# A routed expert layer: the second layer's weights move from a resident table into the record that is loaded per block

## The chip, the cores and the metric

The kernel runs on one core of one Trainium2 chip. The metric is the time of one execution on the device, in microseconds (us). Three executions of the kernel before took 617.39, 623.59 and 632.64 us, with a median of 623.59.

## The reference

The input x has 16 batches of 512 tokens with 128 features. Each batch has its own scales, shifts and gates, from a small matmul of `silu(c)`. The work then has two halves.

```python
h = layernorm(x) * (1 + ca) + sa
x = x + ga * attention(h)          # a decaying recurrence over 512 tokens, two heads
h = layernorm(x) * (1 + cb) + sb
x = x + gb * experts(h)
# experts(h), 8 experts, the 2 best of each token:
logits = einsum('th,eh->te', h, router_w)
topk_logits, topk_idx = top_k(logits, 2);  probs = softmax(topk_logits)
hmid = gelu(einsum('th,efh->etf', h, w1) + b1)      # 128 -> 256
y    = einsum('etf,ehf->eth', hmid, w2) + b2        # 256 -> 128
out  = the two chosen y, weighted with probs and added
```

All of it is in float32. The expert biases b1 and b2 are not zero in the inputs that are used.

## The kernel before

**First stage.** The kernel goes through the 16 batches in a pipeline written out by hand. It computes attention, the residual and the router. A token's two experts form one of 28 pairs (a lower and an upper expert). Each token's row of 388 floats (normalised activations, residual, gate, two weights, its number) is scattered by GpSimd into a region in DRAM that belongs to its pair, so that tokens of a pair lie together.

Meanwhile the weights are prepared. TensorE turns w1 and w2; ScalarE copies them out of PSUM (`copy_weights`). The first layer's turned weights go to `w1b[partition, expert, SIDE]`, where SIDE is F = 256 floats of weights and 2 of bias. The second layer's turned weights go to `w2t[partition, expert, half, 128]`, which stays in SBUF. For each pair, SyncE's queue (SP) stores two sides of `w1b` as one record of `records` in DRAM (`store_record`, 56 DMAs in all). A record has RECORD = 2 x SIDE = 516 floats per partition.

**Expert stage.** VectorE builds a table of up to 91 blocks of 128 tokens, which says where each block's rows start, which pair it has, and the two experts of that pair. Then 91 blocks run in a pipeline over all engines. Which work of which block an engine does is set by the order of its own program and by semaphores:

- SP (lines 370 to 386), for block i: the registers of four blocks are loaded when i is divisible by 4 (lines 373 and 375); in the first blocks a blank is written behind the tokens of some pair (`make_blank`, line 361); the rows of block i are loaded into `blk` (line 382), after the output of block i-8 is stored; the record of the block's pair is loaded into `rec` (line 384), one of four buffers, after the gelu of block i-4 is done.
- TensorE, in its iteration i: `turn_block(i+3)` (line 565), `first_layer(i+2)` (line 572, which waits for the record of block i+2), `second_layer(i)` (line 581). Each of the layers is four float32 matmuls, which the profile shows as eight. Every four iterations it loads registers with the block's two experts (lines 593 and 595) and reads `w2t` at the address that they give.
- ScalarE: the copy of the turned block (line 720) and the gelu with bias (line 727).
- VectorE: output bias, weighting, residual (lines 1038 to 1060); it has register loads of its own for the bias rows (lines 1068 and 1070).
- GpSimd: the gate (line 1198) and the store of the output by an indirect DMA (line 1203).

`rec_loaded`, `g_ready`, `y_made` and `stored` are the semaphores that count records loaded, gelus done (four per block), second layers done (one per block) and outputs stored. `wait(engine, semaphore, value)` at line 24 issues a wait if the value is over zero. `column(j)` gives the place of a first-layer matrix in the record: side j // 2, half j % 2.

Of the kernel before, what the change touches and what calls it, by code (L numbers as in the profile page):

```python
# [10 lines left out]
ENGINE = mybir.EngineType  # L11

P = 128
# [4 lines left out]
HALVES = 2  # L18


def wait(engine, semaphore, value):

    if value > 0:
        engine.wait_ge(semaphore, value)


def adaln_retention_moe(nc, x, w_write, w_read, decay, log_alpha, router_w, w1, b1, w2, b2, c, wmod, out):
# [3 lines left out]
    E, F = b1.shape  # L31
# [13 lines left out]
    BLOCKS = (TOKENS - NP) // P + NP  # L45
# [2 lines left out]

    H2, X1, GATE, PA, PB, TOKEN, ROW = 0, P, 2 * P, 3 * P, 3 * P + 1, 3 * P + 2, 3 * P + 4

    SIDE = F + HALVES
    RECORD = 2 * SIDE

    region = nc.dram_tensor("region", [DUMP + P, ROW], F32, kind="Internal").ap()
# [3 lines left out]
    with ExitStack() as ctx:  # L58
        def sb(name, shape, dt=F32):
            return ctx.enter_context(nc.sbuf_tensor(name, shape, dt))  # L60

        def psum(name, shape):
            return ctx.enter_context(nc.psum_tensor(name, shape, F32))

        def sem(name):
            return ctx.enter_context(nc.semaphore(name))
# [46 lines left out]
        w1_raw = sb("w1_raw", [P, EH, P])  # L113
        w2_raw = sb("w2_raw", [P, E, F])
        w1b = sb("w1b", [P, E, SIDE])
        w2t = sb("w2t", [P, E, HALVES, P])
        b2_rows = sb("b2_rows", [P, E, P])

        XR, RR = 4, 4
# [40 lines left out]
        table_u = sb("table_u", [32, P], U32)  # L160
# [3 lines left out]
        BR, CR, OR = 8, 4, 4  # L164
        blk = sb("blk", [P, BR, ROW])
        rec = sb("rec", [P, CR, RECORD])
        ht = sb("ht", [P, 2, P])
        g = sb("g", [P, 2, 4, P])
# [5 lines left out]
        bank = [psum(f"bank{i}", [P, T]) for i in range(8)]  # L174
# [87 lines left out]
        g_ready = sem("g_ready")  # L262
        y_made = sem("y_made")
# [25 lines left out]
        def three(i):  # L289
            return i if 0 <= i < B else None  # L290

        def column(j):
            return j // 2 * SIDE + j % 2 * P

        def bias(j):
            return j // 2 * SIDE + F + j % 2

        with nc.Block() as block:
            @block.sync
            def _(sp):  # L300
# [11 lines left out]
                def store_record(p):  # L312
                    for side, e in enumerate(PAIRS[p]):
                        sp.dma_start(records[p, :, side * SIDE:(side + 1) * SIDE], w1b[:, e, :]).then_inc(records_stored, 16)

# [39 lines left out]
                for p in range(0, NP, 4):  # L355
                    _, values = nc.values_load_multi_w_load_instructions(  # L356
                        blanks_u[0:1, p:p + 4], engines=(ENGINE.SP,), min_val=0, max_val=DUMP)
                    ahead += values

                def make_blank(p):  # L360
                    sp.dma_start(region[bass.ds(ahead[p], P), :], blank[:]).then_inc(blanked[p % 4], 16)
# [8 lines left out]
                for i in range(BLOCKS):  # L370
                    if i % 4 == 0:
                        n = min(4, BLOCKS - i)
                        _, at = nc.values_load_multi_w_load_instructions(
                            table_u[0:1, i:i + n], engines=(ENGINE.SP,), min_val=0, max_val=DUMP)
                        _, which = nc.values_load_multi_w_load_instructions(
                            table_u[1:2, i:i + n], engines=(ENGINE.SP,), min_val=0, max_val=NP - 1)
                    if i < NP:
                        sp.wait_ge(blanked[i % 4], 16 * (i // 4 + 1))
                        if i + 4 < NP:
                            make_blank(i + 4)  # L380
                    wait(sp, stored[(i - BR) % OR], 16 * ((i - BR) // OR + 1) if i >= BR else 0)
                    sp.dma_start(blk[:, i % BR, :], region[bass.ds(at[i % 4], P), :]).then_inc(blk_loaded[i % BR], 16)
                    wait(sp, g_ready, 4 * (i - CR + 1))
                    sp.dma_start(rec[:, i % CR, :],
                                 records[bass.ds(which[i % 4], 1), :, :].rearrange("a p r -> p (a r)")
                                 ).then_inc(rec_loaded[i % CR], 16)
# [4 lines left out]
            def _(pe):  # L391
                mm, turn = nc.tensor.matmul, nc.tensor.transpose
# [130 lines left out]
                for j in range(NM):  # L523
                    last = mm(bank[4][:, j * B:(j + 1) * B], wmod_sb[:, j * P:(j + 1) * P], silu_ct[:],
                              start=True, stop=True)
# [9 lines left out]
                for s in range(B + 2):  # L535
                    a, b, e = three(s), three(s - 1), three(s - 2)
# [25 lines left out]
                def turn_block(i):  # L562
                    pe.wait_ge(blk_loaded[i % BR], 16 * (i // BR + 1))
                    wait(pe, ht_ready, i - 1)
                    turn(bank[7 * (i % 2)][:, 0:P], blk[:, i % BR, H2:H2 + P], ident[:]).then_inc(blk_turned, 1)  # L565

                def first_layer(i):
                    pe.wait_ge(ht_ready, i + 1)
                    pe.wait_ge(rec_loaded[i % CR], 16 * (i // CR + 1))
                    wait(pe, g_ready, 4 * (i - 1))  # L570
                    for j in range(4):
                        last = mm(bank[1 + i % 2][:, j * P:(j + 1) * P], rec[:, i % CR, column(j):column(j) + P],  # L572
                                  ht[:, i % 2, :], start=True, stop=True)
                    last.then_inc(mid_made, 1)

                def second_layer(i, pair):
                    wait(pe, y_step, 2 * (i - 1))
                    for j in range(4):
                        pe.wait_ge(g_ready, 4 * i + j + 1)
                        w = w2t[:, bass.ds(pair[j // 2], 1), j % 2, :].rearrange("p a d -> p (a d)")  # L580
                        last = mm(bank[3 + i % 2][:, (j // 2) * P:(j // 2 + 1) * P], g[:, i % 2, j, :], w,  # L581
                                  start=(j % 2 == 0), stop=(j % 2 == 1))
                    last.then_inc(y_made, 1)

# [3 lines left out]
                    if i < 2:  # L588
                        first_layer(i)
                for i in range(BLOCKS):  # L590
                    if i % 4 == 0:
                        n = min(4, BLOCKS - i)
                        _, lower = nc.values_load_multi_w_load_instructions(
                            table_u[2:3, i:i + n], engines=(ENGINE.PE,), min_val=0, max_val=E - 1)
                        _, upper = nc.values_load_multi_w_load_instructions(
                            table_u[3:4, i:i + n], engines=(ENGINE.PE,), min_val=0, max_val=E - 1)
                    if i + 3 < BLOCKS:
                        turn_block(i + 3)
                    if i + 2 < BLOCKS:
                        first_layer(i + 2)  # L600
                    second_layer(i, (lower[i % 4], upper[i % 4]))

            @block.scalar
            def _(act):
# [67 lines left out]
                def copy_weights(q):  # L672
                    act.wait_ge(weights_turned, q + 1)
                    if q < 4:
                        dst, src = w1b[:, 2 * q:2 * q + 2, 0:F], bank[6 + q % 2][:].rearrange("p (e f) -> p e f", f=F)
                    else:
                        dst, src = w2t[:, 2 * q - 8:2 * q - 6, :, :].rearrange("p e a d -> p (e a d)"), bank[6 + q % 2][:]
                    activation(dst, src, ACT.Copy).then_inc(weights_copied, 1)  # L678

                act.wait_ge(s_c, 16)  # L680
# [14 lines left out]
                for s in range(B + 2):  # L695
                    a, b, e = three(s), three(s - 1), three(s - 2)
# [43 lines left out]
            def _(dve):  # L740
# [324 lines left out]
                for i in range(-1, BLOCKS + 1):  # L1065
                    if i % 4 == 3 and i + 1 < BLOCKS:
                        n = min(4, BLOCKS - i - 1)
                        _, lower = nc.values_load_multi_w_load_instructions(
                            table_u[2:3, i + 1:i + 1 + n], engines=(ENGINE.DVE,), min_val=0, max_val=E - 1)
                        _, upper = nc.values_load_multi_w_load_instructions(  # L1070
                            table_u[3:4, i + 1:i + 1 + n], engines=(ENGINE.DVE,), min_val=0, max_val=E - 1)
                        pairs = list(zip(lower, upper))
                    later, now = 0 <= i + 1 < BLOCKS, 0 <= i < BLOCKS
                    if later:
                        bias_lower(i + 1, pairs[(i + 1) % 4][0])
                    if now:
                        add_lower(i)
                    if later:
                        bias_upper(i + 1, pairs[(i + 1) % 4][1])
                    if now:  # L1080
                        add_upper(i)
                    if i >= 1:
                        finish(i - 1)
# [151 lines left out]
```

## Time and profile before

| what | value |
|---|---|
| median of three runs | 623.59 us |
| the profiled execution | 625.54 us |
| its span, first to last instruction | 623.7 us |
| mean granted TensorE clock | 0.85 of full speed |
| PE / PE weight load | 432.1 us (69%) / 398.1 us (64%) |
| DVE / ACT / POOL | 307.4 us (49%) / 246.2 us (39%) / 268.3 us (43%) |
| DMA | 85.60 MB, mean 137 GB/s |
| chain that ended last, largest shares | issue 39%, DMA 22%, POOL 17% |

The names of engines in the profile are PE (TensorE matmul), PEld (its weight load), DVE (VectorE), ACT (ScalarE), POOL (GpSimd) and SP (SyncE). A "q" behind a name means the engine's sequencer, which waits, loads registers and issues DMAs. Busy shares are averages over both stages. The chain is followed back from the last instruction, at each step to what released it; "issue" is time in which the profile shows nothing that was waited for. The first stage ends and the table is made near 329 us, where the loads of the first blocks leave; the rest is the expert stage.

### The profile page before, as it was taken

The page shows a single profiled execution, that of the slowest core. Times are in us where ns is not written, and L with a number is a line of the kernel's source. Part 1 is how long each engine was busy: PE and PEld are TensorE (multiplying, and loading weights), DVE is VectorE, ACT ScalarE, POOL GpSimd, SP SyncE. Part 2 cuts the span into 40 slices and gives each one's busy share as a digit, 9 for nine tenths or more (in the row PEclk, how much of TensorE's full clock was granted, in tenths as well). Part 3 has the DMA queues.
Part 4 walks back from the last instruction along what each step waited for, and adds up shares of the span by engine and source line. Part 5 has one row for each costly group of instructions (what it writes and reads, how often), then busy time and mean ns, then how long its engine had stood idle before and what let it go on. Part 6 is the DMA issues. An engine that isn't in the chain of part 4 may idle for free.

```text
span 623.7 us, 12672 instructions
## 1 busy us (share of the span) xinstructions
PE 432.1 (69%) x3123; PEld 398.1 (64%) x3123; DVE 307.4 (49%) x1379; ACT 246.2 (39%) x736; POOL 268.3 (43%) x373
## 2 busy tenths in 40 slices
PE   6778788777777878777304766587677777677770
PEld 5567777766666767767303666577566767677670
DVE  5345665456665565544520544454455445445451
ACT  5644334344344344423202444354444435444440
POOL 4222554354445554433410444344545444544543
PEclk9988877677888787766655999998999889999996
DMA  4862133332244343221137777765566565666630
GB/s 141 216 123 62 56 115 107 120 111 68 92 112 115 114 120 114 95 69 51 65 115 221 207 220 231 211 195 172 169 175 187 171 183 171 177 181 174 173 90 1
DMA packets 66934, 85.60 MB, mean 137 GB/s; under 512 B 8367, under 2 KB 50691, under 8 KB 66864
## 3 DMA queue, kind: packets, MB, share of 16 engines
q1 hardware_dynamic: 59856, 67.85, 39.6%
q0 software_dynamic: 7008, 16.93, 7.5%
q8 instruction: 29, 0.48, 0.3%
q14 instruction: 41, 0.34, 0.2%
HBM read 54.66 MB, written 31.85 MB: 139 GB/s over the span
## 4 chain that ended last, share of the span: by engine, by line
issue 39%; DMA 22%; POOL 17%; PE 6%; SPq 6%; DVE 4%; ACT 2%; DVEq 2%; POOLq 1%
DMA blk<-region 11%; DMA out<-o_b,blk 9%; POOL region L1100 9%; POOL rstd L1090 3%; PE bank L572 3%; POOL rk_g L1107 2%; POOL mix_w L1115 2%; PE bank L581 2%; DMA x_in<-in_L_attn_out 1%; DVE u_b L1038 1%; PE bank L565 1%; SPq L356 1%; DVE y_b L1054 1%; ACT g L727 1%; SPq L339 1%
## 5 line engine op out<-in xcount | busy, mean ns | idle before, releaser
L1203 POOL DMA_INDIRECT out<-o_b,blk x91 | 91.6, 1006 | 41.6 <-issue 41.6
L572 PE MATMUL bank<-ht,rec 128*128 128x128 f32 x728 | 104.5, 290 | 3.0 <-ACT g L727 2.1
L727 ACT ACTIVATE g<-bank,rec 128x128 f32<-128x128 f32 x364 | 103.2, 374 | 3.5 <-PE bank L581 3.5
L581 PE MATMUL bank<-w2t,g 128*128 x728 | 100.8, 284 | 0.2 <-DVE y_b L1054 0.2
L572 PEld LDWEIGHTS bank<-ht,rec 128*128 128x128 f32 x728 | 94.6, 203 | 3.7 <-issue 2.3
L1100 POOL DMA_INDIRECT region<-rows,slots x64 | 64.6, 1010 | 74.5 <-DVE slots L857 62.6
L720 ACT ACTIVATE ht<-bank 128x128 f32<-128x128 f32 x91 | 25.2, 277 | 177.1 <-PE bank L565 177.1
L1198 POOL TENSOR_TENSOR f_b<-y_b,blk 128x128 f32<-128x128 f32 x91 | 41.0, 450 | 125.2 <-DVE y_b L1054 124.2
L581 PEld LDWEIGHTS bank<-w2t,g 128*128 128x128 f32 x728 | 93.3, 201 | 0.4 <-issue 0.4
L565 PE MATMUL bank<-ident,blk 128*128 128x128 f32 x91 | 28.9, 317 | 91.2 <-DMA blk<-region 68.4
L1038 DVE TENSOR_SCALAR u_b<-b_rows,blk 128x128 f32 x91 | 41.0, 451 | 76.4 <-issue 57.6
L565 PEld LDWEIGHTS bank<-ident,blk 128*128 128x128 f32 x91 | 13.3, 146 | 102.3 <-DMA blk<-region 62.8
L1090 POOL TENSOR_TENSOR rstd<-var_eps,minus_half 128x4 f32<-128x4 f32 x32 | 33.2, 1038 | 99.5 <-DVE var_eps L765 98.8
L1049 DVE SCALAR_TENSOR_TENSOR y_b<-bank,blk,u_b 128x128 f32<-128x128 f32 x91 | 31.7, 349 | 87.2 <-issue 55.7
L396 PE MATMUL bank<-ident,xhat 128*128 128x128 f32 x128 | 26.4, 341 | 58.6 <-ACT xhat L611 58.6
L396 PEld LDWEIGHTS bank<-ident,xhat 128*128 128x128 f32 x128 | 16.8, 168 | 65.0 <-ACT xhat L611 62.4
L457 PE MATMUL bank<-z,kept 128*128 128x128 f32 x256 | 52.7, 344 | 0.0
L457 PEld LDWEIGHTS bank<-z,kept 128*128 128x128 f32 x256 | 47.7, 261 | 0.0
L794 DVE TENSOR_TENSOR rows<-x_in,bank 128x512 f32<-128x512 f32 x16 | 11.0, 688 | 56.1 <-PE bank L457 56.1
L611 ACT ACTIVATE xhat<-rows,shift,rstd 128x128 f32<-128x128 f32 x64 | 26.3, 481 | 30.4 <-DVE shift L770 30.4
L631 ACT ACTIVATE z<-bank 128x512 f32<-128x512 f32 x32 | 19.0, 596 | 45.1 <-PE bank L414 45.1
L453 PE MATMUL bank<-mix_w,h_t 128*128 128x128 f32 x128 | 35.3, 372 | 0.7 <-ACT w2t L678 0.7
(173 smaller groups left out, 745.1 us busy)
## 6 DMA issues: line engine op xcount, KB each, us to landing
rec<-records SPq DMA_DIRECT2D x91, 258.0 KB, 3.2
blk<-region SPq DMA_DIRECT2D x91, 194.0 KB, 2.9
records<-w1b SPq DMA_DIRECT2D x56, 129.0 KB
region<-blank SPq DMA_DIRECT2D x29, 194.0 KB, 3.3
x_in<-in_L_attn_out SPq DMA_DIRECT2D x16, 256.0 KB, 8.5
rows<-gate_rows_dram SPq DMA_DIRECT2D x16, 256.0 KB, 8.3
w_raw<-in_L_ffn_w SPq DMA_DIRECT2D x8, 256.0 KB, 7.1
out<-o_b,blk POOLq DMA_INDIRECT x91, 2.6
```

What stands on the lines that cost most here:

```text
L396: last = turn(dst[:, i * P:(i + 1) * P], src[:, i * P:(i + 1) * P], ident[:])
L453: mm(dst, h_t[:, n % 2, i * P + 1:(i + 1) * P + 1], mix_w[:, n % 2, 2, :], start=True, stop=False)
L457: last = mm(dst, kept[:, h, cols], z[:, i, h * P:(h + 1) * P], start=False, stop=(h == H - 1))
L565: turn(bank[7 * (i % 2)][:, 0:P], blk[:, i % BR, H2:H2 + P], ident[:]).then_inc(blk_turned, 1)
L572: last = mm(bank[1 + i % 2][:, j * P:(j + 1) * P], rec[:, i % CR, column(j):column(j) + P], ht[:, i % 2, :], start=True, stop=True)
L581: last = mm(bank[3 + i % 2][:, (j // 2) * P:(j // 2 + 1) * P], g[:, i % 2, j, :], w, start=(j % 2 == 0), stop=(j % 2 == 1))
L727: activation(g[:, i % 2, j, :], bank[1 + i % 2][:, j * P:(j + 1) * P], ACT.Gelu, bias=rec[:, i % CR, bias(j):bias(j) + 1]).then_inc(g_read ...
L1038: ts(u_b[:, i % 2, :], of_pair(e), blk[:, i % BR, PA:PA + 1], None, ALU.mult).then_inc(u_ready, 1)
L1090: nc.gpsimd.tensor_tensor(rstd[:, which, :], var_eps[:, which, :], minus_half[:], ALU.pow).then_inc(ln_rstd[which], 1)
L1100: nc.gpsimd.indirect_dma_start(region, bass.IndirectOffsetOnAxis(slots[:, n % RR, i:i + 1], 0), row(n)[:, i, :], None).then_inc(scattered[ ...
L1198: nc.gpsimd.tensor_tensor(f_b[:, i % 2, :], y_b[:, i % 2, :], blk[:, i % BR, GATE:GATE + P], ALU.mult).then_inc(f_gated, 1)
L1203: nc.gpsimd.indirect_dma_start(out_rows, bass.IndirectOffsetOnAxis(blk[:, i % BR, TOKEN:TOKEN + 1].bitcast(U32), 0), o_b[:, i % OR, :], No ...
```

## The change

The record of a pair now holds the second layer's weights of both experts too: SIDE grows from 258 to 514 floats, and RECORD from 516 to 1028 floats per partition (4112 bytes). `w2t` goes, and `w1b` has its place for these weights. `second_layer` reads its weights from `rec`, so TensorE loads no registers in the block loop. Since `rec` is now read until the second layer is done, SP waits for `y_made` instead of `g_ready` before it loads the next record into a buffer. VectorE's register loads stay, as do those of SP.

```diff
-    SIDE = F + HALVES
+    SIDE = F + HALVES + F
...
-        w2t = sb("w2t", [P, E, HALVES, P])
...
-                    wait(sp, g_ready, 4 * (i - CR + 1))
+                    wait(sp, y_made, i - CR + 1)
                     sp.dma_start(rec[:, i % CR, :],
...
-                def second_layer(i, pair):
+                def second_layer(i):
                     wait(pe, y_step, 2 * (i - 1))
                     for j in range(4):
                         pe.wait_ge(g_ready, 4 * i + j + 1)
-                        w = w2t[:, bass.ds(pair[j // 2], 1), j % 2, :].rearrange("p a d -> p (a d)")
-                        last = mm(bank[3 + i % 2][:, (j // 2) * P:(j // 2 + 1) * P], g[:, i % 2, j, :], w,
+                        at = column(j) + F + HALVES
+                        last = mm(bank[3 + i % 2][:, (j // 2) * P:(j // 2 + 1) * P], g[:, i % 2, j, :], rec[:, i % CR, at:at + P],
                                   start=(j % 2 == 0), stop=(j % 2 == 1))
                     last.then_inc(y_made, 1)
...
-                    if i % 4 == 0:
-                        n = min(4, BLOCKS - i)
-                        _, lower = nc.values_load_multi_w_load_instructions(
-                            table_u[2:3, i:i + n], engines=(ENGINE.PE,), min_val=0, max_val=E - 1)
-                        _, upper = nc.values_load_multi_w_load_instructions(
-                            table_u[3:4, i:i + n], engines=(ENGINE.PE,), min_val=0, max_val=E - 1)
...
-                    second_layer(i, (lower[i % 4], upper[i % 4]))
+                    second_layer(i)
...
-                        dst, src = w2t[:, 2 * q - 8:2 * q - 6, :, :].rearrange("p e a d -> p (e a d)"), bank[6 + q % 2][:]
+                        dst, src = w1b[:, 2 * q - 8:2 * q - 6, F + HALVES:], bank[6 + q % 2][:].rearrange("p (e f) -> p e f", f=F)
```

## Rows read from the trace of the kernel before

**Rows 1.** Windows, L581: stretch, PE busy (matmuls), PEld, clock, DMA share, GB/s.
```profile
350.30:426.90 76.60, 25.36 (x192) 23.37 (x192) 1.00 0.71 208
426.90:599.80 172.90, 66.46 (x472) 61.58 (x472) 0.95 0.60 175
```

**Rows 2.** Waits of the engines from 350.3 to 599.8; us, times, longest.
```profile
PE bank L565 <- DMA blk<-region: 50.1, 38, 2.9
...
PE bank L565 <- issue: 20.4, 12, 1.9
```

**Rows 3.** SP's own waits in that stretch.
```profile
SPq L382 <- DMA out<-o_b,blk: 76.5, 40, 4.1
SPq L384 <- ACT g L727: 12.6, 18, 1.8
```

**Rows 4.** Chain of waits, 480 to 520: start, us, what.
```profile
479.75 2.73 DMA out<-o_b,blk
...
492.80 2.87 DMA out<-o_b,blk
...
495.82 2.40 DMA blk<-region
```

**Rows 5.** PE's register loads, line 593 (line 595 alike): ns min/median/max.
```profile
L593 PEldq FUSED_REGOPS  x84: 146/148/151, 350.0 to 603.3; - x84
```

**Rows 6.** Timeline, 499.5 to 506.6: start, us, engine, line.
```profile
499.55 0.34 SPq L382 DMA_DIRECT2D blk<-region  x1
...
501.11 0.33 SPq L384 DMA_DIRECT2D rec<-records  x1
...
502.93 1.06 PE L581 MATMUL bank<-w2t,g 128*128 x8
...
504.40 0.33 PE L565 MATMUL bank<-ident,blk 128*128 128x128 f32 x1 [0.41 <-DMA blk<-region]
...
505.47 1.06 PE L581 MATMUL bank<-w2t,g 128*128 x8
```

**Rows 7.** Window of the first stage.
```profile
20.00:325.00 305.00, 217.78 (x1522) 198.40 (x1518) 165.22 (x874) 114.83 (x258) 125.61 (x140) 0.77 0.36 101
```

**Rows 8.** Timeline, 510.4 to 515.
```profile
510.50 0.33 SPq L382 DMA_DIRECT2D blk<-region  x1
...
511.00 0.30 PE L565 MATMUL bank<-ident,blk 128*128 128x128 f32 x1 [1.90 <-issue]
...
511.02 0.33 SPq L384 DMA_DIRECT2D rec<-records  x1
...
512.79 1.91 PE L581 MATMUL bank<-w2t,g 128*128 x8
```

**Rows 9.** Landing of the rows issued at 511.54.
```profile
DMA to landing us min/median/max: 2.8/2.8/2.8
```

**Rows 10.** Timeline, 520.3 to 526.9.
```profile
520.47 0.33 SPq L384 DMA_DIRECT2D rec<-records  x1
...
523.69 0.33 SPq L382 DMA_DIRECT2D blk<-region  x1
...
526.19 0.33 PE L565 MATMUL bank<-ident,blk 128*128 128x128 f32 x1 [1.35 <-DMA blk<-region]
```

**Rows 11.** SP's timeline, 375.2 to 379.6.
```profile
375.30 0.36 SPq L384 DMA_DIRECT2D rec<-records  x1
...
379.20 0.34 SPq L382 DMA_DIRECT2D blk<-region  x1
```

**Rows 12.** PE's timeline, 381.9 to 382.3.
```profile
382.03 0.33 PE L565 MATMUL bank<-ident,blk 128*128 128x128 f32 x1 [0.76 <-DMA blk<-region]
```

**Rows 13.** Window of a slow clock.
```profile
511.30:514.70 3.40, 3.40 (x18) 3.40 (x17) 0.95 (x4) 1.31 (x5) 1.45 (x2) 0.50 0.85 227
```

**Rows 14.** Timeline of PE after a longer pause.
```profile
543.33 0.33 PE L565 MATMUL bank<-ident,blk 128*128 128x128 f32 x1 [2.89 <-DMA blk<-region]
...
544.40 1.06 PE L581 MATMUL bank<-w2t,g 128*128 x8
```

## The prediction

> **What bounds the kernel now.** I read the windows first, to split the launch into stages and to count blocks by the second layer's matmuls, eight a block: 24 blocks in 76.6 us (3.19 us each) while blank rows are still being written, then 59 in 172.9 us (2.93 each), at a granted clock of 0.95 and with the DMA engines busy 0.60 of the time, so neither is full [rows 1]. The waits say what is late: PE's turn of a block waits 50.1 us for the block's rows to land and 20.4 us for nothing that the profile shows [rows 2]; SP's issue of those rows waits 76.5 us for an old output to be stored, its issue of the record only 12.6 us, for the gelu [rows 3]. The chain shows the ring: an output store starts at 479.75 and the next one on the chain at 492.80, 13.05 us and four blocks later, with a row load behind each [rows 4]. So the kernel is a ring of latencies, and the record's load is hidden beside it.
>
> **What the change removes.** Every fourth block PE loses two table loads and eight checked register steps of 0.146 us [rows 5], the whole pause some 2 us and more. What of it is exposed is the turn's wait with no releaser, 20.4 us [rows 2]: 0 to -20 us. The address steps before the second layer go too; its eight matmuls take 1.06 us with them [rows 6], and they run while the first layer does: nothing.
>
> **What it adds in the first stage.** The 56 record stores grow from 129 KB (128 partitions x 258 floats) to 257 KB, 7.2 MB more. The DMA engines are busy 0.36 of that stage's 305 us [rows 7], and nothing waits for these stores before the blocks begin. I take 0; without that cover some 5 us. ACT's four copies only get another destination: 0.
>
> **What it adds in the blocks.** The record (two sides) is 514 KB, not 258, the rows of a block 194 KB, and SP issues record i only when the second layer of block i-4 is done, not its gelu. Queued behind that wait on SP are the rows of block i+1, the blank writes and SP's register loads.
>
> The permission moves far. Counted from the first, record 57 leaves SP at 501.11 and second layer 53 ends at 502.93 + 1.06 = 503.99 [rows 6]; record 60 leaves at 511.02 and second layer 56 ends at 512.79 + 1.91 = 514.70 [rows 8]: 2.9 and 3.7 us later, in blocks of 2.93.
>
> That closes a **new ring** of two blocks: second layer i-4 ends; SP issues record i and rows i+1; both land; PE turns i+1, does first layer i, then second layer i-2, whose end permits record i+2. Its links:
> - Permission to issue: 0.15 us (an output landed at 492.80 + 2.87 = 495.67, the rows it held back left at 495.82) [rows 4].
> - Record issue to rows i+1 usable. No row has a 514 KB record. Two rows and a record issued 0.5 us apart (646 KB, from 510.50) have the last landed 1.04 + 2.8 = 3.84 us after the first issue [rows 8, 9]; two of each (904 KB, from 499.55, the last at 501.11) release the turn at 504.40, after 4.85 us [rows 6]. The new pair has 708 KB, nearest the first: I take 4.05, with 4.85 as the upper end and as the lower 3.3, which the old record and the rows behind it took (511.02 to 514.34) [rows 8, 9].
> - Turn to the end of the second layer: 504.40 to 505.47 + 1.06 = 2.13 us [rows 6].
>
> Sum 6.33 us for two blocks. But every fourth block SP loads its registers between record i-1 and rows i: 520.47 to 523.69, 3.2 us where 0.52 is usual, and the rows, alone by then, release the turn at 526.19, 2.5 us later [rows 10]. That leg is 0.15 + 3.2 + 2.5 + 2.13 = 7.98. The legs alternate in one chain, as the loads always precede the rows of a block divisible by four: 14.3 us for four, **3.58 us per block**. The chain of the other parity has slack and joins on PE. For the 63 blocks from the 28th: 63 x (3.58 - 2.93) = +41 us.
>
> With blanks ahead of the rows, the ordinary leg carries 902 KB, so 4.85, in all 7.1; the register leg is 0.15 + 3.9 (375.30 to 379.20 [rows 11]) + 2.83 (to the turn at 382.03 [rows 12]) + 2.13 = 9.0. Four blocks take 16.1 us, 4.03 each: 24 x (4.03 - 3.19) = +20 us.
>
> In this ring PE has two iterations of about 2.1 us in each leg at most, so it stands idle near 4 us before the turn of a register leg. Its own register loads would have been hidden there: the removal counts for nothing, not -20. The old ring lies inside: the store that permits rows i is of block i-8, and lands some 4.5 us after a second layer that is two blocks earlier than the one that now permits the record.
>
> **The clock.** It is granted 1.00 and 0.95 in the two stretches [rows 1], but fell to 0.50 from 511.3 to 514.7 [rows 13], just after PE had been idle 1.90 us; turn and both layers then took 511.00 to 514.70, 3.70 us, not 2.13 [rows 8]. After a pause of 2.89 us it stayed up: the second layer took 1.06 [rows 14]. A pause of 4 us has no row. I take one slow iteration on the chain in three of every four groups of four blocks: 22 x 0.75 x 1.6 = +26 us; the ends are 0 and both legs slow always, +70.
>
> Sum: 0 + 41 + 20 + 26 = +87 on the profiled execution's 625.5 us (span 623.7): **713 us**. The median of the runs, 623.6, is 0.3% below it, which changes nothing here.
>
> The row of three transfers moved 646 KB in 3.84 us [rows 8, 9]. The Trainium skill (DMA: Bandwidth & Descriptors, Anatomy of one DMA) fits some 2.0 us fixed plus the bytes at 436 GB/s, for the GpSimd path: estimated by it those bytes take 3.5 us and the new pair 3.7, and the sum would be near 705. The trace stands above it, so the row is kept.
>
> **Rivals.**
> A, the forecast, 0.79: the new ring binds, 713. Its own range is 671 (landing 3.3 and no clock loss: 13.6 us for four blocks, 15.4 with blanks) to 765.
> B, the record stays hidden and PE's register loads were what mattered: 625.5 - 20 = 605, faster. For it: 20.4 us of turns behind them [rows 2]. Against: the permission comes about a block later and the load is longer than a block. 0.04.
> C, the wait stays hidden, but the bytes slow the rows in the old ring: 258 KB more cost 4.85 - 3.84 = 1.0 us per landing, once per ring of four blocks: 87 x 0.25 = +22, less 20: 627, within 2%. B and C hold if landing plus 0.15 + 2.13 us fits in two blocks of 2.93, so up to 3.6 us; 4.05 doesn't, even without the register leg. 0.06.
> D, TensorE at half clock after every wait, both legs slow: 17.5 us for four blocks (4.4), 19.3 with blanks (4.8): +91 + 39, so 755. For it: a pause before each leg and the fall at 511.3 [rows 8, 13]. Against: the pause of 2.89 us that cost nothing [rows 14]. 0.11. The Trainium skill (TensorE: Matmul & The Clock Gate, HAM oscillation) has it so: where the work between two DMA waits is shorter than the wait, each piece starts at the low clock.
>
> The range, 668 to 765, takes in A with its unknown landing, and D; it leaves out B, C and the sum of all upper ends. Faster by over 2% is B, 0.04; within 2% C, 0.06; slower the rest, 0.90. Two per cent is what a measurement of this kernel can tell.
>
> **What would show it.** SP's record issue waits for PE's second layer, 80 us or more in all, and its wait for stores is nearly gone; second layers end in pairs, with a wide gap once in four blocks, after SP's table loads; the record lands about 3.7 us after its issue; blocks are 3.6 to 4.0 us apart; the clock dips more often; the stage before 325 us is as it was. A short total wait at the record (B, C), or a longer first stage, would prove it wrong.

## The result, and the profile after

The changed kernel takes 724.6 us (median of 4 runs, 719.84 to 729.54) beside 627.2 us for the kernel before. The ratio is 1.168, with a 95% interval from 1.148 to 1.188: slower. Ratios leave out executions that ran in a slower state than the others of the same kernel, so they can differ from the quotient of the medians beside them, which is 1.155 here. The forecast was 713 us with a range from 668 to 765. In a later comparison on a chip of its own the changed kernel took 714.0 us, 1.137 times the kernel before (1.131 to 1.143). The two intervals do not overlap, so the loss is known as 14 to 17%. The profiled execution took 719.84 us, with a span of 718.1.

The windows of the second layer's matmuls (line 580 now), cut at the same blocks as [rows 1]; columns as there: stretch, PE busy (matmuls), PEld busy, clock, DMA share, GB/s.

```profile
352.80:460.00 107.20, 33.01 (x192) 31.12 (x192) 0.82 0.69 206
460.00:695.90 235.90, 73.11 (x472) 68.51 (x472) 0.89 0.64 193
```

The 24 blocks with blank writes take 107.2 us, not 76.6: 4.47 us each, not 3.19. The 59 after them take 235.9, not 172.9: 4.00 each, not 2.93. The two differences are 30.6 and 63.0 us, 93.6 together, and the span grew by 94.4. So the first stage has no share in the loss. TensorE's clock is lower than it was, 0.82 and 0.89 against 1.00 and 0.95. The DMA engines are at 0.64 of the time, hardly above their 0.60: they carry more and are still not full.

The waits of the same stretch, the engines' first and then SP's own (us in total, times, longest), which answer to [rows 2, 3]:

```profile
PE bank L564 <- DMA blk<-region: 131.6, 63, 5.5
...
SPq L383 <- PE bank L580: 186.0, 64, 6.2
```

PE waits 131.6 us for rows where it waited 50.1, and its wait for nothing visible (20.4) is gone with the register loads. SP no longer waits for a store at all. It waits 186 us at the record's issue, for the second layer. The timeline shows the new ring over four blocks; of PE and SP, the instructions on the chain (the cuts are marked):

```profile
514.16 1.27 PE L580 MATMUL bank<-rec,g 128*128 128x128 f32 x5
...
515.60 0.33 SPq L383 DMA_DIRECT2D rec<-records  x1
...
516.12 0.33 SPq L381 DMA_DIRECT2D blk<-region  x1
...
519.85 0.33 PE L564 MATMUL bank<-ident,blk 128*128 128x128 f32 x1 [1.49 <-DMA blk<-region]
520.02 1.06 PE L571 MATMUL bank<-ht,rec 128*128 128x128 f32 x8
...
520.92 1.06 PE L580 MATMUL bank<-rec,g 128*128 128x128 f32 x8
522.14 0.33 SPq L383 DMA_DIRECT2D rec<-records  x1
...
525.36 0.33 SPq L381 DMA_DIRECT2D blk<-region  x1
...
527.83 0.48 PE L564 MATMUL bank<-ident,blk 128*128 128x128 f32 x1 [3.05 <-DMA blk<-region]
528.10 1.92 PE L571 MATMUL bank<-ht,rec 128*128 128x128 f32 x8
...
529.80 1.69 PE L580 MATMUL bank<-rec,g 128*128 128x128 f32 x8
```

Read it as two legs. In the ordinary one, a second layer ends at 515.43; the record leaves at 515.60 and the rows at 516.12; they release the turn at 519.85, and that iteration's second layer ends at 521.98: 6.55 us. In the register leg, the record leaves at 522.14, 0.16 us after that. SP then loads its registers, and the rows leave only at 525.36, 3.22 us later. The turn starts at 527.83 after a pause of 3.05 us, and now both layers are slow, 1.92 and 1.69 us instead of 1.06. The second layer ends at 531.49, a leg of 9.51 us. The window over that iteration has the granted clock (the last three columns are clock, DMA share and GB/s):

```profile
528.00:531.80 3.80, 3.80 (x22) 3.80 (x23) 0.00 (x0) 1.47 (x6) 0.05 (x1) 0.59 0.44 170
```

Read off the same instructions for the records of that chain from the 30th to the 86th, 14 legs of each kind, the means in us are:

```
leg        end to record   record to rows   rows to turn   turn to end    sum
ordinary       0.20             0.54            4.03           2.38       7.15
register       0.17             3.22            2.46           2.94       8.79
```

Together they are 15.9 us for four blocks, and a quarter of that, 3.99, is the 4.00 us per block of the window.

### The profile page after: what moved, and what is told of

It is laid out like the page before. It is cut to its first block, busy times and chain, and to the rows that moved or that the text cites. A ratio compares the mean times of both kernels' runs of the same rounds, so it can differ in the third digit from the quotient of the medians.

```text
span 718.1 us, 11898 instructions
## 1 busy us (share of the span) xinstructions
PE 464.5 (65%) x3123; PEld 426.7 (59%) x3123; DVE 305.1 (42%) x1379; ACT 246.7 (34%) x736; POOL 268.2 (37%) x373
## 4 chain that ended last, share of the span: by engine, by line
issue 27%; DMA 23%; PE 19%; POOL 15%; SPq 12%; DVE 1%; ACT 1%; POOLq 0%; DVEq 0%
DMA blk<-region 21%; PE bank L571 8%; PE bank L580 8%; POOL region L1093 8%; SPq L372 3%; SPq L374 3%; POOL rstd L1083 3%; SPq L383 2%; PE bank L564 2%; POOL rk_g L1100 2%; POOL mix_w L1108 2%; DMA x_in<-in_L_attn_out 1%; SPq L355 1%; SPq L360 1%; SPq L338 1%
## 5 line engine op out<-in xcount | busy, mean ns | idle before, releaser
L564 PE MATMUL bank<-ident,blk 128*128 128x128 f32 x91 | 33.3, 366 | 154.5 <-DMA blk<-region 154.4
L571 PE MATMUL bank<-ht,rec 128*128 128x128 f32 x728 | 120.0, 319 | 2.5 <-DMA rec<-records 1.8
L580 PE MATMUL bank<-rec,g 128*128 128x128 f32 x728 | 116.5, 313 | 0.1
L571 PEld LDWEIGHTS bank<-ht,rec 128*128 128x128 f32 x728 | 111.1, 233 | 3.6 <-issue 2.9
L580 PEld LDWEIGHTS bank<-rec,g 128*128 128x128 f32 x728 | 109.4, 230 | 0.3 <-DVE y_b L1047 0.3
L395 PE MATMUL bank<-ident,xhat 128*128 128x128 f32 x128 | 24.6, 323 | 56.4 <-ACT xhat L604 56.4
```

What stands on the lines that cost most here:

```text
L395: last = turn(dst[:, i * P:(i + 1) * P], src[:, i * P:(i + 1) * P], ident[:])
```

## The experiments

All ratios below are to the kernel before, run on the same chip, with 95% intervals. Differences in us between two variants that ran on different chips are less certain: the medians of the kernel before lie between 627.8 and 632.5 us on these chips.

**The parts of the change alone.** First the permission alone, on the kernel before:

```diff
-                    wait(sp, g_ready, 4 * (i - CR + 1))
+                    wait(sp, y_made, i - CR + 1)
```

> The kernel before, with only the permission to load the record moved from the gelu to the second layer of block i-4; record 258 KB, register loads on TensorE kept. Theory of the new ring (second layer, record and rows, turn, first layer, second layer): the ordinary leg is 0.15 + 3.4 + 2.13 = 5.7 us, the register leg 8.0, so 3.4 us per block and 3.8 with blanks, and some 10 to 25 us for the clock: 665 to 690 us. Rival, the bytes are what made the changed kernel slow: within 2% of the kernel before, some 625.

Measured: 689.3 us, 1.098 (1.089 to 1.108). The one wait costs some 60 us without a byte more. Its trace has the ring in its windows: 100.5 us for 24 blocks (4.19 each, 3.8 were expected) and 207.0 for 59 (3.51 each, 3.4 expected). SP waits at the record:

```profile
355.30:455.80 100.50, 32.26 (x192) 30.55 (x192) 0.85 0.54 159
455.80:662.80 207.00, 65.53 (x472) 60.69 (x472) 0.97 0.50 147
...
SPq L384 <- PE bank L581: 155.3, 79, 5.9
```

The DMA engines are at 0.50 here, less than in [rows 1], in a kernel that is a tenth slower.

Then the bytes alone: the kernel before with a padded record. The padding is set to zero once, and nothing reads it.

```diff
-    SIDE = F + HALVES
+    SIDE = F + HALVES + F
...
                 nc.gpsimd.memset(blank[:], 0.0)
+                nc.gpsimd.memset(w1b[:, :, F + HALVES:], 0.0)
```

> The kernel before, with a record padded to 514 KB whose second half nobody reads; the permission stays at the gelu, the second layer reads the resident table. Theory of the new ring: without the late permission the old ring holds, and 258 KB more delay the rows by 1.0 us once per four blocks: 87 x 0.25 = +22, some 647 us. Rival, the bytes are what made the changed kernel slow: 700 us or more.

Measured: 647.4 us, 1.026 (1.015 to 1.037), so about 16 us. The permission and the bytes cost 60 and 16 us one by one; the changed kernel has lost 86 us in the later comparison, so most of its loss is in the permission.

Then TensorE's register loads, from both sides. Put back into the changed kernel:

```diff
                 for i in range(BLOCKS):
+                    if i % 4 == 0:
+                        n = min(4, BLOCKS - i)
+                        _, lower = nc.values_load_multi_w_load_instructions(
+                            table_u[2:3, i:i + n], engines=(ENGINE.PE,), min_val=0, max_val=E - 1)
+                        _, upper = nc.values_load_multi_w_load_instructions(
+                            table_u[3:4, i:i + n], engines=(ENGINE.PE,), min_val=0, max_val=E - 1)
```

> The changed kernel with TensorE's register loads put back every fourth block, their values unused. Theory of the new ring: they fall into TensorE's pause before the register leg's turn and cost nothing: the changed kernel's 725 us within 1%. Rival, the removal did bring its 20 us and the loss elsewhere was larger: 745 us.

Measured: 713.5 us, 1.132 (1.121 to 1.143). That lies below the changed kernel's first interval (1.148 to 1.188), so the changed kernel was run again:

> The changed kernel once more, unchanged, as the measure for its variants: the same with register loads put back on TensorE took 1.132 times the kernel before, with an interval of 1.121 to 1.143; the changed kernel 1.168, interval 1.148 to 1.188. If those register loads are hidden and neutral, this run is at 1.13 to 1.16. If they help by filling the pauses, it stays at 1.16 or above.

Measured: 714.0 us, 1.137 (1.131 to 1.143), the same as with the register loads. They are hidden in this ring, to within the per cent that stays open because the two were timed on different chips.

Taken out of the kernel before (the whole `if i % 4 == 0` group on TensorE goes, and `w = w2t[:, (i + j // 2) % E, j % 2, :]`, so that the second layer leaves out the choice of experts):

> The kernel before without TensorE's register loads: the second layer reads the resident weights of fixed experts, so the choice of experts in the second layer is left out; record and permission as before. If the 20.4 us of turns that waited for nothing in the profile are on the old ring: 605 us. If the ring's other members (output store, VectorE's own register loads) take it back: 618 to 627.

Measured: 615.3 us, 0.979 (0.968 to 0.990). It lies between the two expectations: some 13 us of the 20.4 come back (7 to 20 by the interval). What takes back the others was not tried.

**Cutting the new ring.** Eight record buffers in the changed kernel:

```diff
-        BR, CR, OR = 8, 4, 4
+        BR, CR, OR = 8, 8, 4
```

> The changed kernel with eight record buffers in place of four, so that the record of block i needs second layer i-8, not i-4. Theory of the new ring: it is cut, the old ring (block i-8 stored, rows i) holds again with the larger record's delay of the rows and without TensorE's register loads: 617 to 640 us. Rival, 31 MB more traffic sets the pace: 690 us or more.

Measured: 641.9 us, 1.015 (1.007 to 1.022), 2 us above the upper end that was expected. Some 70 us of the loss are gone with the same traffic. SP waits for stores again, as in the kernel before:

```profile
SPq L381 <- DMA out<-o_b,blk: 101.0, 49, 5.4
```

**The register leg.** SP loads the registers of four blocks before the wait that stands ahead of the last record before them:

```diff
+                def block_registers(first):
...
+                at, which = block_registers(0)
                 for i in range(BLOCKS):
-                    if i % 4 == 0:
...
                     sp.dma_start(blk[:, i % BR, :], region[bass.ds(at[i % 4], P), :]).then_inc(blk_loaded[i % BR], 16)
+                    mine = which[i % 4]
+                    if i % 4 == 3 and i + 1 < BLOCKS:
+                        at, which = block_registers(i + 1)
                     wait(sp, y_made, i - CR + 1)
```

> The changed kernel with SP's register loads of four blocks moved ahead of the wait for the permission of the record before them, where SP stands idle. Theory: the register leg (8.8 us in the changed kernel's trace) becomes an ordinary one (7.15), and its pause with the clock loss shrinks: 59 x 0.41 + 24 x 0.5 = -36 us, and up to 10 more: 675 to 690 us. Rival, the register loads only fill a wait for the transfers: 720 us as the changed kernel.

Measured: 683.1 us, 1.071 (1.062 to 1.080). That is 31 us below the 714.0 of the changed kernel by the medians and 41 by the two ratios; 36 were worked out from the legs.

**The order of rows and record.** The record of block i-1 is issued after the rows of block i:

```diff
-                for i in range(BLOCKS):
...
+                for i in range(BLOCKS + 1):
...
+                    if i:
+                        wait(sp, y_made, i - CR)
+                        sp.dma_start(rec[:, (i - 1) % CR, :],
...
```

> The changed kernel with the rows of block i+1 issued ahead of the record of block i, so that they no longer queue behind its permission; the record still waits for the second layer. Theory: a leg is then 0.17 + some 3.5 for the record alone + 2.1 = 5.8 us for two blocks, with the register loads partly in the way: 3.1 to 3.3 us per block, 645 to 670 us. Rival, the record's own landing is the length of the leg, whatever stands behind it: above 700 us.

Measured: 679.2 us, 1.071 (1.062 to 1.080), above the 645 to 670 that were expected. The direction held and the size did not. In its trace from 360 to 620 SP now waits at both places:

```profile
SPq L387 <- DMA out<-o_b,blk: 70.9, 30, 4.4
SPq L390 <- PE bank L589: 50.1, 46, 3.2
```

The record now queues behind the rows, and these behind the old ring's store: as these waits read, one queue in order couples the two rings either way. No further run tests that.

**The clock.** Five matmuls of the identity after each second layer of the changed kernel:

```diff
                     second_layer(i)
+                    for _ in range(5):
+                        mm(bank[5][:, 0:P], ident[:], ident[:], start=True, stop=True)
```

> The changed kernel with five matmuls of the identity into an unused bank after each second layer, which only keep TensorE at work in its pauses. Theory: the slow clock costs the ring about 1.06 us in four blocks (0.25 in the ordinary leg, 0.81 in the register leg), 23 us in all, and most of it comes back: 700 to 710 us. Rivals: the pause is too long for them to fill, no change (720 to 725); or they stand in the way of the turns, and it gets slower than 730.

Measured: 698.5 us, 1.107 (1.098 to 1.115): more work, and 16 us below 714.0 (19 by the two ratios). The windows of the second layer in its trace have the full clock:

```profile
358.00:453.60 95.60, 25.37 (x192) 23.38 (x192) 1.00 0.79 233
453.60:674.30 220.70, 62.36 (x472) 57.47 (x472) 1.00 0.68 208
```

3.98 us per block with blanks and 3.74 without, against the 4.03 and 3.58 that the prediction had before its clock term. The two stretches are 11.6 and 15.2 us shorter than in the first trace of the changed kernel, 27 together, of which the medians of later runs show 16.

**Both rings open.** Eight record buffers and sixteen for the rows, in the changed kernel and in the one before, and sixteen for the rows alone in the changed one:

```diff
-        BR, CR, OR = 8, 4, 4
+        BR, CR, OR = 16, 8, 4
```

> The changed kernel with eight record buffers and sixteen buffers for rows, so that neither ring is closed after a few blocks: rows i need the output of block i-16. Theory, all that bound either kernel was a ring of latencies: VectorE and TensorE then set the pace, near 2.7 us per block, 610 us. Rival, with 790 KB per block the DMA engines (busy 0.81 of the time at 3.07 us per block with eight record buffers alone) are the next bound: 625 to 640 us.

> The kernel before with eight record buffers and sixteen buffers for rows, small records and resident second-layer weights. Theory, its ring of store and rows is what bound it: near 2.7 us per block with TensorE's and VectorE's register loads, 600 to 612 us. Rival, register loads on three engines already set the pace: 620 to 630 us. If this is below the changed kernel with the same buffers, the larger record is a loss on its own.

> The changed kernel with sixteen buffers for rows and its four record buffers. Theory: the record's ring of two blocks stays closed, and the older ring, which this opens, lay inside it: 714 us within 1%, as the changed kernel. Rival, the sixteen buffers for rows were what brought 556 us: below 680.

Measured: 556.3 us, 0.884 (0.880 to 0.888), for the changed kernel; 575.8 us, 0.915 (0.911 to 0.919), for the one before; 715.3 us with four record buffers, 1.154 (1.133 to 1.174); the kernel before had a median of 627.9 there, which gives 1.139. Both open versions beat both kernels, and both beat what was expected of them. With four record buffers the buffers for rows bring nothing, as expected: that ring lay inside. Windows of the second layer, the changed kernel's two and then those of the one before:

```profile
348.00:405.40 57.40, 25.46 (x192) 23.36 (x192) 1.00 1.04 397
405.40:531.40 126.00, 63.87 (x472) 57.36 (x472) 1.00 0.98 358
```
```profile
350.80:410.30 59.50, 25.36 (x192) 23.37 (x192) 1.00 0.89 289
410.30:551.60 141.30, 62.34 (x472) 57.45 (x472) 1.00 0.68 204
```

2.14 us per block against 2.39, both at full clock. What separates them is in the waits from 360 to 540 of the one before, a line that the changed one doesn't have:

```profile
PE bank L565 <- issue: 34.2, 19, 2.5
```

The chain of the same kernel from 400 to 540 has TensorE alone in it, and such pauses:

```profile
by line: PE bank L572 37.7%; PE bank L581 37.5%; issue 18.4%; PE bank L565 6.6%
```

So TensorE's register loads are exposed once TensorE is the bound. That is what the change removes, and with both rings open the change gains 19.5 us. No run took the loads alone out of the open kernel, so that all of the gain is theirs is read from the trace and not tested. The larger record costs no more than that gain although it lands later, in the median 5.4 us after its issue and not 3.1, from 430 to 530 (the first line is the changed kernel's, the second that of the one before):

```profile
rec<-records SPq DMA_DIRECT2D x44, 514.0 KB, 5.4
```
```profile
rec<-records SPq DMA_DIRECT2D x42, 258.0 KB, 3.1
```

## Why the prediction was right, and where its terms were off

**The mechanism.** The new ring of two blocks, from second layer to record, rows, turn and second layer, is what binds. The permission alone cost some 60 us, more buffers for the record gave most of the loss back, and more for the rows alone gave none. The legs stand in the timeline as they were laid out, with SP's register loads in every second one. SP's wait at the record, 186.0 us, is above the 80 that were asked for, and the first stage did not grow.

**Permission to issue**: 0.15 us forecast, 0.17 to 0.20 measured.

**Record issue to the turn in the ordinary leg**: this term of the sum was too small. 4.05 us was taken, by the nearest row; the mean was 0.54 + 4.03 = 4.57, nearer to the upper end of 4.85. The mean hides two groups: nine of the 14 legs took 4.09 to 4.25 us, close to the row, and five took 4.97 to 5.69. What lengthens the five is not shown. The 0.5 us are some 7 to 8 us of the total in the late stretch.

**The landing of the pair.** Estimated by the Trainium skill (DMA: Bandwidth & Descriptors, Anatomy of one DMA) the pair would have landed in 3.7 us. The trace stands above it: none of the 14 legs took less than 4.09. The Trainium skill gives this fit per DMA, and for those that GpSimd issues.

**The register leg**: 3.2 us to the rows and 2.5 to the turn forecast, 3.22 and 2.46 measured. Turning it into an ordinary leg was worth 31 us by the medians, 41 by the ratios.

**The blocks with blanks**: 4.03 us forecast before the clock term, 3.98 with the clock held up; 4.33 with it, 4.47 measured.

**The clock**: +26 us forecast. The mean iteration took 2.94 us in the register leg and 2.38 in the ordinary one, not 2.13. That is 1.06 us for four blocks where 1.2 was taken, so about 23 us: this term was a little too large and hides a part of the one that was too small. One slow iteration in three of every four groups was assumed; 9 of the 14 register legs had one, and 3 of the 14 ordinary ones. Keeping TensorE busy took off 27 us in the traces and 16 in the medians. The pause before the turn of a register leg was put at near 4 us; it was 3.26 in the mean, 2.71 to 3.94 before the nine slow iterations and 2.68 to 3.63 before the five at full clock, so its length alone did not decide.

The Trainium skill (TensorE: Matmul & The Clock Gate, HAM oscillation) has each piece start at the low clock where the work between two DMA waits is shorter than the wait. The trace agrees at the turn of 527.83, where 2.13 us of work and a pause of 3.05 came before slow layers. It disagrees at the turn of 481.51, where 2.12 us of work and a pause of 3.20 came before layers at full clock:

```profile
481.51 0.33 PE L564 MATMUL bank<-ident,blk 128*128 128x128 f32 x1 [3.20 <-DMA blk<-region]
481.68 1.07 PE L571 MATMUL bank<-ht,rec 128*128 128x128 f32 x8
482.58 1.06 PE L580 MATMUL bank<-rec,g 128*128 128x128 f32 x8
```

So rival D, with every leg slow, was out: it had 17.5 us for four blocks, and the trace has 15.9.

**The removal of the register loads counted for nothing**: right for this ring (713.5 and 714.0 us). Rival B's 20 us were not to be had in full even in the kernel before (some 13 were).

**The first stage** was as it had been: the DMA engines were busy 0.41 of the time instead of 0.37 up to the first turn, which came at 328 us, 4 us earlier. The other runs have that turn from 330 to 335.

**The old ring** lies further inside than the prediction says. The rows of block i wait for the store of block i-8, and the record ahead of them in the queue for the second layer of block i-5, which is three blocks later and not two. The conclusion stands: no wait of SP for a store is left.

**The upper end of 765** has no sum of its own in the prediction. D comes to 755, and all upper ends added (4.85 us in the ordinary leg, +70 for the clock) to some 770. Nothing hangs on it, as 724.6 lies well inside.

**Rival C** had the bytes at +22; alone they cost 16.

What the prediction did not see is that both kernels were a step away from a much faster one. It named latency rings as the bound and didn't ask what the work alone would take.

## What to carry to other kernels

When a load's permission moves from one step to a later one, write down the ring that it closes: who frees the buffer, what is issued then, what queues behind that issue, who waits for the landing, and how many blocks further the next release is. Divide the length of the ring by its blocks and compare that with the present time per block. If it is longer, add buffers together with the change. The cost that was removed from TensorE was worth nothing while TensorE waited; the same change was 14% slower with four record buffers and 3% faster than its counterpart once both rings were open. Instructions that an in-order queue runs between a release and the next issue, here 2.7 us of register loads, belong ahead of the wait for that release.

## What had not been expected of the hardware

The DMA engines moved 358 to 397 GB/s at a share of 0.98 to 1.04 in the changed kernel with deep buffers. That is 365 to 382 GB/s per unit of busy share. With four record buffers the same records went at 193 GB/s and a share of 0.64, 302 per unit. So the rate rose by 1.85 while the share rose by 1.5: the busy share is no straight measure of the room that is left. The open kernel before, with records of 258 KB, has 300 per unit at 0.68 (204 GB/s) and 325 at 0.89 (289 GB/s). As the figure rises with the load in both, these rows do not show that a larger record is carried more cheaply per byte.

At 2.14 us per block the DMA engines are full by their share, and TensorE is busy for 115.7 of 126 us:

```profile
405.40:531.40 126.00, 115.70 (x1004) 112.84 (x1004) 85.32 (x296) 77.42 (x295) 86.22 (x118) 1.00 0.98 358
```

The expectations for the open versions, 610 us and 600 to 612, were some 50 and 30 us too high. They took 2.7 us per block for VectorE and TensorE with their register loads; the traces have 2.14 and 2.39. In the changed kernel 23.5% of the chain from 400 to 540 are VectorE's register loads (lines 1061 and 1063 there). Whether taking them out would bring anything, with the DMA engines full, was not tried.
